# A third expert in halves, a later second normalisation and input statistics in pairs, in a fused attention and expert kernel

**Profiler page.** One profiled execution on the slowest core, in us unless ns is written; L12 is line 12 of the kernel. 1 busy time (PEld: TensorE's weight loads), 2 busy tenths in 40 slices (PEclk: granted clock), 3 DMA queues, 4 the chain that ended last, 5 costly groups with the idle time before them and its releaser, 6 DMA issues.

```text
span 2060.8 us, 25002 instructions
## 1 busy us (share of the span) xinstructions
PE 1852.2 (90%) x9366; PEld 899.2 (44%) x9366; DVE 1210.5 (59%) x2763; ACT 657.2 (32%) x987; POOL 406.9 (20%) x311
## 2 busy tenths in 40 slices
PE   4966898999999998988998999968989999999995
PEld 2432343444444444434444445635644444444442
DVE  7756767566756666656666666555464554645441
ACT  3212333222222222222222234423344444444441
POOL 3222222221312212212212200011210303203012
PEclk9988999999999999999999999989999999999998
DMA  6102432222232222241222144433274545545441
GB/s 211 54 11 87 102 82 57 57 56 52 49 76 66 57 62 42 51 73 42 46 57 47 35 141 167 131 50 98 58 189 130 134 121 153 137 146 139 122 122 21
DMA packets 248805, 181.79 MB, mean 88 GB/s; under 512 B 157602, under 2 KB 205106, under 8 KB 248430
## 3 DMA queue, kind: packets, MB, share of 16 engines
q1 hardware_dynamic: 241518, 163.42, 30.1%
q0 software_dynamic: 7168, 16.78, 4.5%
HBM read 115.02 MB, written 27.39 MB: 69 GB/s over the span
## 4 chain that ended last, share of the span: by engine, by line
PE 63%; DVE 26%; DMA 3%; ACT 3%; issue 3%; POOL 1%; SPq 1%; POOLq 0%; ACTq 0%; DVEq 0%
PE ph L1621 25%; PE py L1656 22%; PE pa L1621 11%; DVE sb_hreg L1439 3%; DVE sb_qreg L1126 2%; DVE sb_nwt L1088 2%; DVE sb_nwt L1086 2%; PE pa L1701 1%; DVE sb_nwt L1117 1%; DVE sb_qb_xh L1162 1%; DVE sb_nwt L1090 1%; DMA sb_arena<-sb_xT 1%; DVE sb_nwt L1193 1%; DVE sb_wp L1209 1%; DVE sb_arena L1180 1%
## 5 line engine op out<-in xcount | busy, mean ns | idle before, releaser
L1439 DVE SCALAR_TENSOR_TENSOR sb_hreg<-sb_hreg 128x512 f16<-128x512 f32 (+1 forms) x288 | 210.8, 732 | 489.2 <-ACT sb_hreg L1029 488.3
L1621 PE MATMUL ph<-sb_arena,sb_w 128*128 128x512 f16 (+1 forms) x1920 | 424.6, 375 | 15.7 <-DVE sb_w L1101 7.3
L1656 PE MATMUL py<-sb_w,sb_hreg 128*128 128x512 f16 x1728 | 402.5, 382 | 8.8 <-DVE sb_hreg L1439 8.7
L1656 PE MATMUL py<-sb_wq_wp,sb_hreg 128*128 128x512 f16 x1344 | 312.0, 381 | 12.4 <-DVE sb_hreg L1439 12.3
L1621 PE MATMUL ph<-sb_arena,sb_wq_wp 128*128 128x512 f16 (+1 forms) x1536 | 312.0, 354 | 0.0
L1621 PEld LDWEIGHTS ph<-sb_arena,sb_w 128*128 128x128 f16 x1920 | 195.0, 103 | 220.6 <-issue 41.2
L1656 PEld LDWEIGHTS py<-sb_w,sb_hreg 128*128 128x128 f16 x1728 | 168.8, 99 | 205.4 <-DVE sb_hreg L1439 14.0
L1024 ACT ACTIVATE sb_hreg<-ph,sb_b1m 128x512 f32<-128x512 f32 (+1 forms) x160 | 96.2, 601 | 407.4 <-PE ph L1621 406.3
L1020 ACT ACTIVATE sb_hreg<-ph,sb_b1d 128x512 f32<-128x512 f32 x128 | 87.8, 686 | 429.9 <-PE ph L1621 429.9
L1621 PEld LDWEIGHTS ph<-sb_arena,sb_wq_wp 128*128 128x128 f16 x1536 | 151.0, 99 | 147.1 <-issue 1.1
L1656 PEld LDWEIGHTS py<-sb_wq_wp,sb_hreg 128*128 128x128 f16 x1344 | 129.9, 98 | 166.4 <-DVE sb_hreg L1439 16.9
(11 more groups left out here) (223 smaller groups left out, 1841.8 us busy)
## 6 DMA issues: line engine op xcount, KB each, us to landing
sb_wp<-in_L_ffn_W_dram SPq DMA_DIRECT2D x136, 512.0 KB, 4.4
sb_xin<-in_x_dram SPq DMA_DIRECT2D x32, 256.0 KB, 2.6
out_dram<-sb_arena SPq DMA_DIRECT2D x32, 256.0 KB, 2.7
z_scratch<-sb_z SPq DMA_DIRECT2D x30, 256.0 KB, 2.0
sb_z<-in_L_xattn_w_dram SPq DMA_DIRECT2D x22, 256.0 KB, 3.1
sb_zT<-in_L_xattn_w_dram SPq DMA_DIRECT2D x10, 256.0 KB, 3.3
sb_rows<-in_L_ffn_b_dram SPq DMA_DIRECT2D x10, 256.0 KB, 4.8
sb_arena<-in_L_xattn_wk_dram SPq DMA_DIRECT2D x4, 512.0 KB, 7.5
```

Source lines behind the costliest of these rows:

```text
L1439: STT(hT[:, i, 1, 0:N], gf[:, i, 0:N], HS, hT[:, i, 0, 0:N], ALU.mult, ALU.subtract).then_inc(h_split, 1)
L1621: x = mm(out, lhs(a, k), rhs(b, k), start=(k == 0 and i == 0), stop=(k == n - 1 and i == 2))
L1656: x = mm(py[:, q, :], hT[:, s % 2, a, j * P:(j + 1) * P], w_of(b), start=(s == 0 and i == 0), stop=(s == FT - 1 and i == 2))
```

**Timings so far.**

- time, median of 3 runs: 2065.87 us (2065.24 to 2073.77)
- the profiled execution's own time: 2062.52 us
- its span in the profile: 2060.8 us
- TensorE matmuls busy: 1852.2 us (90%)
- VectorE busy: 1210.5 us (59%)
- ScalarE busy: 657.2 us (32%)
- GpSimd busy: 406.9 us (20%)
- chain that ended last: TensorE 63%, VectorE 26%, DMA 3%, ScalarE 3%
- mean granted clock of TensorE: 0.958

**Computes.**

```python
# _L0_xattn_ref: attention without softmax over 154 context tokens, then a feed-forward network
attn = einsum('bhqd,bhkd->bhqk', l2norm(q), l2norm(k))
x = Q + einsum('bhqk,bhkd->bhqd', attn, v) @ wo + bo      # heads joined
x = x + gelu(layernorm2(x) @ w1 + b1) @ w2 + b2
# _L0_ffn_ref: expert choice
Sm = swapaxes(softmax(einsum('bsh,eh->bse', x, Wg)), 1, 2)
G, I = top_k(Sm, 256)                                     # tokens of each expert, each batch
ex = take_along_axis(x[:, None], I[..., None], axis=2)
out = G[..., None] * (gelu(ex @ W1 + b1) @ W2 + b2)       # per expert
new_x = zeros_like(x).at[arange(b)[:, None, None], I].add(out)
# reference
x = x + tanh(g_xattn) * _L0_xattn_ref(layernorm(x), ctx, ctx, ...)
x = x + tanh(g_ffn) * _L0_ffn_ref(layernorm(x), ...)
```

**Modification.** Expert 2 also runs in halves; the order is 0, 1, 2 on the first batch, then 2, 0, 1 on the second, then five whole experts. Weights that a half can't keep are loaded and converted again: 76 groups in place of 68. In the dense stages Z goes to slots 6, 12, 17 and 23 (from 3, 8, 14, 19), H to 10, 16, 21 and 26 (from 5, 10, 16, 21), L two or three slots behind H. The statistics of the input are worked out for tiles 0 and 1 at slot 20 and for tiles 2 and 3 at slot 1 of the next stage, where they were worked out for all four at slots 28 and 29. The search of the first batch starts at slot 1 of stage 5 (from slot 26 of stage 4), its steps run from slot 22 of stage 5 on; the steps of the second are six slots apart, not three. The probabilities are widened by GpSimd and spread by 16 TensorE transposes, in four groups, in place of the DMA round trip. Lists of tokens move accordingly.

```diff
-ITEMS = [(0, (0,)), (1, (0,)), (0, (1,)), (1, (1,))] + [(e, (0, 1)) for e in range(2, 8)]
+HALVES = 6
+HALF_DENSE = 4
+ITEMS = [(0, (0,)), (1, (0,)), (2, (0,)), (2, (1,)), (0, (1,)), (1, (1,))] + [(e, (0, 1)) for e in range(3, 8)]
...
-ROUTE = (5, 10, 16, 21)
+ROUTE = (10, 16, 21, 26)
...
     if 1 <= g < DENSE:
-        put(1, *[("Y", g - 1, j) for j in range(4)])
-        put(3, ("y", g - 1))
         for j in range(4):
-            put(ROUTE[j] - 2, ("Z", g - 1, j))
+            put(j, ("Y", g - 1, j))
+        put(5, ("y", g - 1))
+        for j in range(4):
+            put((6, 12, 17, 23)[j], ("Z", g - 1, j))
             put(ROUTE[j], ("H", g - 1, j))
-            put(ROUTE[j] + 1, ("L", g - 1, j))
+            put(ROUTE[j] + 2 + j // 3, ("L", g - 1, j))
+    if g == HALF_DENSE + 1:
+        put(1, ("s1", 0), ("ex", 0), ("s2", 0), ("px", 0))
+        for n in range(4):
+            put((5, 9, 15, 20)[n], ("pt", 0, n))
+    for k, (h, c, d) in enumerate(((5, 22, 25), (5, 27, 30), (6, 1, 5), (6, 6, 9), (6, 11, 15), (6, 16, 20), (6, 21, 25), (6, 26, 30))):
+        if g == h:
+            put(c, ("kc", 0, k))
+            put(d, ("k", 0, k))
...
     if g + 2 < DENSE:
         for j in range(4):
-            put((10, 16, 22, 27)[j], ("R", g + 2, j))
-        put(28, ("S", g + 2))
-        put(29, ("s", g + 2), ("N", g + 2, 0))
-        pass
-    if g == 4:
-        put(26, ("s1", 0), ("ex", 0), ("s2", 0))
-        put(28, ("pt", 0))
+            put((10, 16, 22, 27)[j], ("r", g + 2, j))
+        put(20, ("u", g + 2, 0))
+        put(26, ("N", g + 2, 0))
+        put(29, ("a", g + 2, 0))
+    if 1 <= g < DENSE - 1:
+        put(1, ("u", g + 1, 1))
...
     for k in range(STEPS):
-        for s, name in ((20 + 3 * k, "kc"), (22 + 3 * k, "k")):
+        for s, name in ((22 + 6 * k, "kc"), (26 + 6 * k, "k")):
...
+            def widen(b):
+
+                pool.wait_ge(tk_prob, b + 1)
...
+                for n in range(4):
+                    pool.tensor_copy(rep[b][:, 512 * n:512 * n + 512].rearrange("p (t c e) -> p t c e", t=4, c=P // E),
+                                     prob_of(b)[:, 4 * n:4 * n + 4, :].unsqueeze(2).broadcast_to([P, 4, P // E, E])
+                                     ).then_inc(tk_wide, 1)
...
+            def pair_stats(h):
+
+                a, b = 2 * h, 2 * h + 2
+                ch.wait()
+                ch(TS(nwt[:, 0, 0:2], mv[:, a:b, 1], EPS, None, ALU.add))
+                rsqrt(2, stat[:, 1, a:b])
+                ch(TT(stat[:, 5, a:b], stat[:, 1, a:b], stat[:, 1, a:b], ALU.mult))
+                ch.wait()
+                ch(TT(stat[:, 5, a:b], stat[:, 5, a:b], mv[:, a:b, 1], ALU.mult))
+                ch.wait()
+                ch(TS(nwt[:, 0, 0:2], stat[:, 5, a:b], EPS, None, ALU.add))
+                rsqrt(2, stat[:, 6, a:b])
+                ch(STT(stat[:, 2, a:b], stat[:, 1, a:b], XS, stat[:, 6, a:b], ALU.mult, ALU.mult))
+                ch.wait()
...
                 elif name == "pt":
-                    pe.wait_ge(tk_prob, i[0] + 1)
-                    tr(out[:, 0:P], prob_of(i[0]).rearrange("p t e -> p (t e)"), ident[:, :]).then_inc(pe_aux, 1)
+                    pe.wait_ge(tk_wide, 4 * i[0] + i[1] + 1)
+                    for n in range(4):
+                        at = (4 * i[1] + n) * P
+                        x = tr(out[:, n * P:(n + 1) * P], rep[i[0]][:, at:at + P], ident[:, :])
+                    x.then_inc(pe_aux, 1)
```

More of the change, by code:

```diff
@@ L108, in turn_tiles @@
 def turn_tiles(i):
-    return [2 * (i % 2), 2 * (i % 2) + 1] if i < 4 else [0, 1, 2, 3]
+    return [2 * (i % 2), 2 * (i % 2) + 1] if i < HALVES else [0, 1, 2, 3]
 def conversions():
@@ L119, in conversions, with load @@
     at[DENSE, 3] = [11]
-    use = {(DENSE, m): order.index((0, m, None)) for m in range(GROUPS)}
-    use.update({(DENSE + 2, m): order.index((0, m, None)) for m in range(GROUPS)})
+    use = {(DENSE + i, m): order.index((0, m, None)) for i in (0, 4) for m in range(GROUPS)}
     use.update({(DENSE + 1, m): order.index((1, m, m)) for m in range(4)})
     ring = 4
-    def load(e, m, g, slot):
+    def load(e, m, g, slot, *used):
         nonlocal ring
@@ L129, in load @@
         ring += 1
-        return len(order) - 1
+        for i in used:
+            use[DENSE + i, m] = len(order) - 1
     for m in range(4, 8):
-        use[DENSE + 1, m] = load(1, m, DENSE + 1, (5, 9, 13, 20)[m - 4])
-        use[DENSE + 3, m] = use[DENSE + 1, m]
+        load(1, m, DENSE + 1, (5, 9, 13, 17)[m - 4], 1)
+    for m in range(8):
+        load(2, m, DENSE + (1 if m < 3 else 2), (21, 25, 29, 1, 5, 9, 13, 17)[m], 2, *((3,) if m >= 4 else ()))
     for m in range(4):
-        use[DENSE + 3, m] = load(1, m, DENSE + 3, 4 * (m + 2))
-    for g in range(DENSE + 4, PHASES):
+        load(2, m, DENSE + 3, (5, 9, 13, 17)[m], 3)
+    for m in range(8):
+        load(1, m, DENSE + (3 if m < 3 else 4 if m == 3 else 5), (21, 25, 29, 1, 5, 9, 13, 17)[m], 5)
+    for g in range(DENSE + HALVES, PHASES):
         e = ITEMS[g - DENSE][0]
         for m in range(GROUPS):
-            use[g, m] = load(e, m, *((g - 1, 24 + 4 * m) if m < 2 else (g, 4 * (m - 2))))
+            load(e, m, *((g - 1, 24 + 4 * m) if m < 2 else (g, 4 * (m - 2))), g - DENSE)
     return order, at, use
@@ L155, in put, with lists @@
         at[p] += events
+    def lists(e, b, p):
+        for n in range(4):
+            put(p + n, ("O", e, b, n))
+        put(p + 6, ("M", e, b))
     if g == DENSE - 1:
@@ L171, in phase_events @@
             for off, name in ((0, "a"), (2, "B"), (2, "C"), (4, "d"), (7 + j % 2, "F"), (11, "g")):
[L172 to L175, removed]
+                if name != "a" or j or g == 0:
+                    put(b + off, (name, g + 1, j))
             if j == 0 and g:
@@ L182, in phase_events @@
         for j in range(4):
-            put((10, 16, 22, 27)[j], ("R", g + 2, j))
-        put(28, ("S", g + 2))
-        put(29, ("s", g + 2), ("N", g + 2, 0))
-        pass
-    if g == 4:
-        put(26, ("s1", 0), ("ex", 0), ("s2", 0))
-        put(28, ("pt", 0))
-    if g == DENSE - 1:
[L191 to L195, removed]
+            put((10, 16, 22, 27)[j], ("r", g + 2, j))
[4 more added lines that the diff above has]
+        put(1, ("u", g + 1, 1))
+    if g == DENSE - 1:
+        lists(0, 0, 9)
+        lists(1, 0, 14)
+        lists(2, 0, 20)
+        put(15, ("gather", 0))
+        put(20, ("gather", 1))
         for n, p in enumerate((23, 24, 27, 28)):
@@ L207, in phase_events @@
         put(11, ("H", 7, 3), ("L", 7, 2))
-        put(12, ("L", 7, 3), ("s1", 1), ("ex", 1), ("s2", 1))
-        put(14, ("pt", 1))
+        put(12, ("L", 7, 3))
+        put(14, ("s1", 1), ("ex", 1), ("s2", 1), ("px", 1))
+        for n in range(4):
+            put(19 + n, ("pt", 1, n))
     for k in range(STEPS):
-        for s, name in ((20 + 3 * k, "kc"), (22 + 3 * k, "k")):
+        for s, name in ((22 + 6 * k, "kc"), (26 + 6 * k, "k")):
             if g == DENSE + s // SLOTS:
                 put(s % SLOTS, (name, 1, k))
[L214 to L235, removed]
+    i = g - DENSE
+    if i == 1:
+        put(0, ("gather", 2))
+        put(12, ("T", 2, 0))
+        put(14, ("T", 2, 1))
+    if i == 2:
+        put(6, ("th", 1))
+        put(7, ("tt", 1))
+        put(9, ("cp", 1))
+        lists(2, 1, 11)
+        put(17, ("gather", 3))
+        lists(0, 1, 18)
+        put(25, ("T", 3, 2))
+        put(27, ("T", 3, 3))
+        lists(1, 1, 25)
+    if i == 3:
+        put(0, ("gather", 4), ("gather", 5))
+        put(12, ("T", 4, 0))
+        put(14, ("T", 4, 1))
+    if i == 4:
+        lists(3, 0, 0)
+        lists(3, 1, 8)
+        put(15, ("gather", 6))
+        put(18, ("T", 5, 2))
+        put(20, ("T", 5, 3))
+    if i == 5:
+        for q in range(4):
+            put(10 + 4 * q, ("T", 6, q))
+        lists(4, 0, 0)
+        lists(4, 1, 8)
+    if i >= HALVES:
         if i + 1 < len(ITEMS):
@@ L239, in phase_events @@
                 put(13 + 3 * q, ("T", i + 1, q))
-        if i >= 3 and i + 2 < len(ITEMS):
-            e = ITEMS[i + 2][0]
+        if i + 2 < len(ITEMS):
             for b in range(2):
-                for n in range(4):
-                    put(16 + 8 * b + n, ("O", e, b, n))
-                put(24 + 4 * b, ("M", e, b))
+                lists(ITEMS[i + 2][0], b, 15 + 9 * b)
     for p in range(SLOTS):
@@ L275, in build @@
     z_rows = [nc.dram_tensor(f"z_scratch{b}", (S, D), F32, kind="Internal").ap() for b in range(B)]
-    prob_rows = [nc.dram_tensor(f"prob_scratch{b}", (P, P), F32, kind="Internal").ap() for b in range(B)]
     wp_rows = nc.dram_tensor("wp_scratch", (P, 8192), F16, kind="Internal").ap()
@@ L310, in x_half @@
         i = g - DENSE
-        return (i // 2, 2 * P * (i % 2)) if i < 4 else (i % 2, 0)
+        return (i // 2 % 2, 2 * P * (i % 2)) if i < HALVES else ((i + 1) % 2, 0)
     def y_banks(g):
@@ L332, in staging @@
     def staging(i):
```

(32 more changed lines are left out.)

**After the run.** The edit saved 4.1% of the run time.

The changed kernel took 1982.83 us (median of 4 runs, 1981.83 to 1985.06) against 2066.18 us for the kernel before in the same comparison: a ratio of 0.959, interval 0.9566 to 0.9615, 83 us less. It is inside the range of 1960 to 2050 us, on its fast side.

The account below looks back on a forecast made before the run. TensorE was taken to bound the kernel, waiting for VectorE in the dense stages. From 2066 us, 48 us of waits, 15 us idle and 8 us of clock go and 10 us are added: 2005 us, range 1960 to 2050.

Parts of the forecast that it names:

- moving z and its transposes apart: Dense stages: four slots or more between z and its transposes, where there were two, give VectorE time for work between.
- The sum: Whole kernel: 2066 us, less 71 us for waits, idle time and clock, plus 10 us added, is 2005 us.
- 73.0 us of named waits: TensorE's waits for z (36.8 us), copied transposes (17.4) and search counts (18.8); two thirds, 48 us, were to go.
- 15 in the expert halves: Of 21.1 us idle from 1300 to 1400 us, 15 us were to go over the expert halves.
- 10 for added work: VectorE: about 30 us of added statistics and 21 us of weight conversions, of which 10 us land on the path.
- the 18.8 us of waits for the counts of the search: TensorE's waits for VectorE's top-k search counts, 18.8 us, placed in the eight dense stages.
- The 8 us: TensorE: a steadier clock gives back 8 us, estimated from the stretches at 0.86.
- The search without the DMA round trip: Top-k search: GpSimd and TensorE spread the probabilities instead of DMA, and comparisons get more room; no separate size.
- The eight more weight groups: Expert halves: 16 more conversions of 1.332 us on VectorE, 21 us, mostly falling where it has room.
- The way to a slower time: If VectorE, not the slots, makes z late, 51 us of added work lands mostly on the path: about 2090 us; 0.11 slower.
- four slots or more between making z and transposing it: Dense stages: the distance the change was said to leave between z and its transpose, where there were two slots.

**Why the prediction was right.**

The time was forecast as 2005 us and came out at 1982.8 us: right in direction and range, with the gain put too small (61 for 83 us).

- **Main cause: the new slots of the second normalisation in the dense stages.** With the normalised rows z, their transposes and the logits put back into the old slots, and all else new, the kernel took 2062.8 us, 80 us more. (That this is the time of before is a balance: its dense stages 1 to 7 took 32 us more than before, since the new statistics cost more with the old slots, and its expert halves 28 us less.) A dense stage gained 10.2 us by the slots with the old input statistics, and 13.5 us with the new ones. The prediction said that moving z and its transposes apart gives VectorE time for the work in between. The effect is right: the waits of TensorE for z (36.8 us) are gone, those for the copied transposes fell from 17.4 to 4.6 us. The reason is only partly right. z was late because it was made right after the head norms of the next chunk (the scaling of its q rows), and now it is made ahead of the following ones; and the transposes must keep clear of those norms too, since they wait for a PSUM bank that the norms release. With z in its new slots and the transposes only two slots later, the kernel took 2033.8 us and waited for the norms; with z back in its old slots, among the norms, and the transposes left late it took 2009.5 us and waited for the split of the hidden columns. How much of the lateness of z was VectorE's meeting GpSimd, told at the end, was not separated from the order of work.
- **The idle time was forecast well, in part by luck.** The sum took 53 us of idle time away (48 of 73.0 us of named waits, 15 in the expert halves, less 10 for added work), and 55.7 us went. But the prediction put the 18.8 us of waits for the counts of the search into the dense stages. They all stood from 1300 to 1400 us, in the expert halves, and were most of the 21.1 us of idle time there of which it counted 15 us as a separate term; so two thirds of them, 12.5 us, were counted twice. What made up for it: 68.4 of the 73.0 us went and not 48 (36.8 for z, 12.8 for the copies, 18.8 for the counts), and so did waits that the sum did not name, 7.1 us for a transposed x of the attention and 6.9 us for the transposed tokens of an expert. Against these a wait for the turned q rose from 2.7 to 24.0 us, which was not foreseen. It takes the new slots (with the old ones and the new statistics it was 2.7 us), and the statistics are half of it (with the new slots and the old statistics it was 12.8 us).
- **The clock was counted at 8 us and gave about 25.** This is the term that was mis-sized, and most of what the forecast lacked. TensorE's matmul time fell from 1852.2 to 1827.4 us with 222 more matmuls. The 8 us were taken only from the stretches at 0.86, while dense stages 2 to 6 ran at 0.94 to 0.96 and now run at 0.99. A long wait could cost about half the speed behind it: after one of 3.95 us, twelve matmuls took 5.11 us in place of 2.75. Not every wait did: in the changed kernel 24 matmuls after a wait of 3.08 us took 7.03 us, and in the run with the transposes two slots behind z 24 of the same after another wait of 3.08 us took 5.34.
- **The added VectorE work was counted at 10 us, and the statistics alone cost 22, by their place and not their amount.** With the second pair's statistics at slot 28 in place of slot 1, the same work on VectorE, the kernel took 1961.1 us; with the old statistics in one chain 1960.6 us. At slot 1 they put off the head norms, the split and the turn of q. Their amount, some 25 dependent instructions or 5 us a stage and 30 us in all, was right: VectorE was busy for 1274.1 us with them and for 1244.0 us with the old ones.
- **The search without the DMA round trip was rightly counted as a gain.** With the round trip back in the new slots the kernel took 2009.6 us, 27 us more: TensorE waited 12.8 us for a turned x that was queued behind the sixteen spreading transfers, and 9.7 us for the first count of the second search. The prediction had read only the wait for the counts, 18.8 us.
- **The expert halves gave 28 us.** They came down from 312.5 to 284.8 us for the same three experts, most of it in the first half (69.1 to 52.4 us). The 15 us that the prediction gave them and the 12.5 us that it counted elsewhere come to the same sum by the double count. The third expert in halves, with the lists, loads and spacing of the search that came with it, has a share of 11 us, since without it the kernel took 1994.3 us. The eight more weight groups show no cost: no wait for a weight group is in TensorE's list, the halves run at a clock of 1.00, and DMA moves up to 195 GB/s in them.
- **The way to a slower time came about only in small part.** It held that VectorE's load, not the slots, makes z late, so that waits only change names. VectorE got 63.6 us more work and the kernel was faster. Of the 68.4 us of waits that went, 21.3 us came back under another name, the turned q.

One small reading was off: the prediction has four slots or more between making z and transposing it, and for the last tile of a chunk it is three.

The effects of the four parts, each undone alone (80, 27, 11 and -22 us), add up to 96 us where 83 were measured. They overlap, as the dense stages show: the statistics cost 6.4 us a stage with the old slots and 3.1 with the new.

**What to carry to other kernels.**

Where engines follow fixed lists in order, look at what stands just ahead of the late instruction on the engine that makes it, and at which shared buffers the waiting one also needs: moving four normalisations of 0.55 us and their transposes was worth 10 us of each dense stage. Look at the matmuls behind a wait of TensorE too; here 2.4 us came on top of 3.95. Added work on an engine with room costs by the slot it gets: the same chains, 5 us a stage, cost 22 us in all at the start of the stage and nothing that could be measured at its end, so that the kernel with them there, at 1961 us, is better than the change. And when a sum is made of waits and of idle time, see where each wait stands, so that none is in both.

**What the runs showed of the hardware.**

Small VectorE instructions stretched beside GpSimd. In dense stage 2 of the kernel before, three chained instructions on 128x4 took 1.24, 1.11 and 1.19 us; the later ones of the same chain take 0.16. Each ended within 0.03 us of the end of a GpSimd product on SBUF (496.20 + 1.24 beside 495.91 + 1.51, 497.68 + 1.11 beside 497.49 + 1.27, 498.82 + 1.19 beside 498.73 + 1.26). The Trainium skill, SBUF — State Buffer, in "SBUF: two separate sides", says that VectorE and GpSimd share a port pair under an exclusive lock that is held for a whole instruction; the rows agree. The three made that z about 3 us later, most of its wait of 3.95 us, an estimate from these rows. Over the whole program two kinds of instruction of the 128x4 chains (lines 1086 and 1088) took 0.241 and 0.247 us on average before and 0.162 after the change, and a z 0.731 and then 0.536; the split of q went the other way, from 1.217 to 1.681 us. By the same reading, the change also moved where the two engines meet. How much of the total gain comes from that was not tried. It does not suffice alone: with the transposes two slots behind z the z's (0.536 us) and these chains (0.162) were as short as in the change, and the kernel was 51 us slower than the change.

Sixteen transfers issued together held their queue for 9.17 us (8.48 us in the other search), so that a transpose behind them was issued that much later; the slots that the consumers had been given did not help it.
